# Attention: key low parts on VectorE, query low parts on GpSimd, new keys' probabilities normalised once per four heads

## The chip, the core and the metric

The kernel runs on one core of one Trainium2 chip. A core has TensorE (PE in the profile), VectorE (DVE), ScalarE (ACT), GpSimd (POOL) and SyncE (SP), each with a queue of its own that runs in order and waits on semaphores; DMAs are issued from the queues of SP, ScalarE and GpSimd. The metric is the device time of one execution in microseconds, lower is better. Instructions on different engines run beside each other, and only what an engine waits for joins them.

## What is computed

Two layers over x of 64 x 32 x 512. The first is a small conditional layer and a mixture of low-rank experts, the second a paged attention and a binarised feed-forward layer. The change lies in the attention. Cut to what matters:

```python
q = rope(rmsnorm(x @ Wq.T)); k = rope(rmsnorm(x @ Wk.T)); v = x @ Wv.T    # 32 query heads, 8 key heads of 128
kc = k_cache[block_table].reshape(bsz, 512, 8, 128)       # 16 pages of 32 keys; vc likewise
k_all, v_all = concatenate([kc, k], 1), concatenate([vc, v], 1)           # 512 cached + 32 new keys
scores = einsum('bqhd,bkhd->bhqk', q, repeat(k_all, 4)) / sqrt(128)
scores = where(valid, scores, -1e30)
o = einsum('bhqk,bkhd->bqhd', softmax(scores), v_all)
```

## The kernel before

The program runs in stages, each with its own block of engine programs: tables, sessions, layer0, projections, attention, output_ffn. The change is inside attention alone (lines 879 to 1317); the stages before it write the queries qT, the new keys kTn and the new values vn to DRAM, and attention leaves oT there for output_ffn.

Attention goes over 64 batch elements, 8 key heads each, one head being a step: 512 steps in 16 groups of 32 (STEPS), of which the middle 14 are a loop. The 4 query heads of a key head with 32 positions each fill 128 partitions. For each head:

- ScalarE rounds the keys of the head, 512 cached and 32 new columns, to the matmul's shorter format (high, L1162, tile khi). GpSimd subtracts that from the keys to get what the rounding lost (low, L1049, tile klo). Queries are split the same way, half a batch element (4 heads, 512 columns) at a time: qhi on ScalarE (L1153), qlo on VectorE (queries, L1234).
- TensorE makes the scores of 544 keys in two halves, each of three products: high by high, high by low, low by high (scores, lines 48 to 50 through split3, tile psS).
- VectorE adds the mask, scales and takes the extreme in one instruction (least, L1257, an instruction that also has a read of its accumulator), writing p_sb and negm.
- ScalarE takes the exponential and its sum (exps, L1169).
- VectorE takes the reciprocal (L1267) and multiplies the 512 cached columns by it in place (norm, L1269), then the 32 new columns into pn_sb (norm_new, L1274).
- TensorE transposes the four 128-column pieces of p_sb (L1103); ScalarE copies them out of PSUM (L1183, tile pT); TensorE multiplies them with the values (products, L1118, tile psO). After every fourth head (G4) one transpose takes the new probabilities of four heads together (L1098 into psN, copied at L1179 to pTn), and products multiplies them with the new values vnew (L1125).
- VectorE copies four heads' output out of PSUM (output, L1283) and ScalarE's queue sends it (L1219).

The order is written out by hand. In step l TensorE does the scores of head l + 5 (AHEAD), the transposes of head l + 2 (TURNED) and the products of head l. ScalarE does the exponential of l + 4, the high part of l + 8 (SPLIT) and the copies of l + 2, the copies first in every fourth step, where it also starts on the next queries. VectorE does the norm of l + 3 and the score reduction of l + 5, then, where due, an output copy, the next mask (L1242) and the next queries' low parts. GpSimd does the low part of l + 8 and, in the first four steps of a batch element, gathers a quarter of the next element's values each (L1042), for which it first copies row numbers (L1034).

Keys, values and queries are double-buffered by batch element. The SP queue, for each element, waits until all eight low parts of the element in the buffer are made (klo_ready), reads 16 page numbers into registers, issues 16 page loads (L981), the new keys (L983) and the queries (L987), and then waits until TensorE is done with the element before and loads the new values (L996). p_ready tells TensorE that a head's probabilities are normalised: before, it is given by norm_new, which comes after the wait for the scores (scores_done).

## Time and profile before

| | |
|---|---|
| median of 3 runs | 2778.72 us (2777.34 to 2780.63) |
| profiled execution, span | 2776.6 us |
| TensorE busy | 2513.6 us, 91% |
| VectorE busy | 1894.9 us, 68% |
| ScalarE busy | 1593.2 us, 57% |
| GpSimd busy | 1446.8 us, 52% |
| DMA | 484.72 MB, mean 175 GB/s |

These are shares of the whole span. Attention takes the slices 14 to 33 of the 40, roughly from 888 to 2300 us, and has its own shares, which windows inside it give. A matmul's end is modelled, so that the start-to-start spacing says more than its duration; VectorE's and ScalarE's records also overlap the next start a little. "Idle before, <-X" names what ended the idle time of an engine. In a timeline, records of one line that follow each other without idle time are merged, and xN counts them.

### The profile page before, as it was taken

To read this page: it belongs to the slowest core of one execution; us is meant where nothing else is said; L and a number is where in the kernel's file an instruction comes from. 1 tells how busy PE (TensorE), PEld (TensorE's weight loads), DVE (VectorE), ACT (ScalarE), POOL (GpSimd) and SP (SyncE) were. 2 spreads that over 40 slices of the span, in tenths; PEclk is the share of its full clock that TensorE was granted. 3 is DMA by queue.
4 is the path that set the end of the run, shared out by engine and by line. 5 is a ranking of instruction groups with operands and counts; after the bars stand their busy time and mean duration, and the time that the engine had idled before them with its cause. 6 is when DMAs were issued, how large, how long until landed. Compare 5 with 4: busy or idle time off the path is not lost. (4 is left out here: it accounts for less than half of the span.)

```text
span 2776.6 us, 56685 instructions
## 1 busy us (share of the span) xinstructions
PE 2513.6 (91%) x16162; PEld 2177.5 (78%) x16162; DVE 1894.9 (68%) x4176; ACT 1593.2 (57%) x4495; POOL 1446.8 (52%) x1236
## 2 busy tenths in 40 slices
PE   6999999999988888888888888888888888999998
PEld 4555877877876888888888888888888886777776
DVE  6434555555512899999999999999999996232221
ACT  2224666666633777777777777777777775222221
POOL 6402777776721666666666666666666660101011
PEclk9999999999998999999999999999999999999999
DMA  3211333333343677777777777777777774323230
GB/s 114 80 57 57 96 97 107 94 94 110 94 148 116 237 250 253 258 253 253 241 245 252 250 258 259 242 240 249 253 259 252 257 272 173 112 78 111 78 110 22
DMA packets 366640, 484.72 MB, mean 175 GB/s; under 512 B 35552, under 2 KB 274400, under 8 KB 363888
## 3 DMA queue, kind: packets, MB, share of 16 engines
q1 hardware_dynamic: 310768, 315.59, 34.2%
q0 software_dynamic: 37376, 134.76, 14.2%
q10 hardware_dynamic: 18432, 33.56, 3.1%
q8 instruction: 34, 0.56, 0.1%
q14 instruction: 30, 0.25, 0.0%
HBM read 391.50 MB, written 92.27 MB: 174 GB/s over the span
## 5 line engine op out<-in xcount | busy, mean ns | idle before, releaser
L1049 POOL TENSOR_TENSOR klo<-kst,khi 128x544 fp32r<-128x544 f32 x512 | 688.3, 1345 | 377.8 <-ACT khi L1162 375.4
L1169 ACT ACTIVATE p_sb<-p_sb,negm 128x544 f32<-128x544 f32 x512 | 381.3, 745 | 336.7 <-DVE negm L1257 317.2
L1118 PE MATMUL psO<-pT,vst 128*128 128x128 f32 x4096 | 542.4, 276 | 0.0
L1118 PEld LDWEIGHTS psO<-pT,vst 128*128 128x128 f32 x4096 | 499.2, 192 | 0.0
L1103 PE MATMUL psTp<-ident,p_sb 128*128 128x128 f32 x2048 | 317.8, 278 | 165.4 <-DVE pn_sb L1274 165.4
L1269 DVE TENSOR_SCALAR p_sb<-p_sb,rtot 128x512 f32<-128x512 f32 x512 | 420.7, 822 | 18.2
L1103 PEld LDWEIGHTS psTp<-ident,p_sb 128*128 128x128 f32 x2048 | 233.0, 141 | 198.3 <-DVE pn_sb L1274 193.0
L1257 DVE CUSTOM_DVE_ANT_0 p_sb<-psS,mask 128x544 f32<-128x544 f32 x512 | 364.0, 711 | 0.9 <-PE psS L50 0.6
L48 PE MATMUL psS<-khi,qhi 128*128 128x272 f32 x1024 | 340.5, 333 | 16.2 <-POOL klo L1049 16.1
L1162 ACT ACTIVATE khi<-kst 128x544 fp32r<-128x544 f32 x512 | 330.6, 646 | 1.5 <-DMA kst<-kTn_dram 1.5
L48 PE MATMUL psP<-whi,xThi 128*128 128x512 f32 x768 | 315.7, 411 | 12.5 <-ACT stage L833 8.8
L1183 ACT ACTIVATE pT<-psTp 128x512 f32<-128x512 f32 x512 | 297.9, 582 | 14.5 <-PE psTp L1103 9.9
L50 PE MATMUL psP<-whi,xTlo 128*128 128x512 f32 x768 | 302.5, 394 | 0.0
L49 PE MATMUL psP<-wlo,xThi 128*128 128x512 f32 x768 | 301.9, 393 | 0.0
L50 PE MATMUL psS<-khi,qlo 128*128 128x272 f32 x1024 | 297.9, 291 | 0.0
L49 PE MATMUL psS<-klo,qhi 128*128 128x272 f32 x1024 | 296.4, 289 | 0.0
L1274 DVE TENSOR_SCALAR pn_sb<-p_sb,rtot 128x32 f32<-128x32 f32 x512 | 285.5, 558 | 7.0 <-PE psS L50 6.9
L1042 POOL DMA_INDIRECT vst<-v_dram,rows x252 | 243.0, 964 | 79.9 <-POOL rows L1034 49.1
L714 POOL TENSOR_TENSOR straight<-straight,crossed 128x512 f32<-128x512 f32 x160 | 209.3, 1308 | 138.6 <-DVE crossed L856 138.6
L789 ACT ACTIVATE squares<-psP 128x128 f32<-128x128 f32 x640 | 167.9, 277 | 190.2 <-PE psP L50 190.1
L1474 POOL TENSOR_TENSOR att<-att,bias 128x512 f32<-128x512 f32 x16 | 20.6, 1287 | 440.6 <-DVE att L1683 440.6
L48 PE MATMUL psW<-wohi,oThi 128*128 128x512 f32 x512 | 206.6, 404 | 8.9 <-DVE wolo L1638 8.9
(186 smaller groups left out, 4827.8 us busy)
## 6 DMA issues: line engine op xcount, KB each, us to landing
kst<-kT_dram SPq DMA_DIRECT2D x1024, 128.0 KB
qT_dram<-stage SPq DMA_DIRECT2D x128, 256.0 KB, 2.3
qst<-qT_dram SPq DMA_DIRECT2D x64, 512.0 KB, 6.2
oT_dram<-oT ACTq DMA_DIRECT2D x128, 256.0 KB, 5.0
raw<-oT_dram SPq DMA_DIRECT2D x32, 1024.0 KB, 6.1
wraw<-wqkv_dram SPq DMA_DIRECT2D x12, 1024.0 KB, 5.0
kTn_dram<-stage SPq DMA_DIRECT2D x32, 256.0 KB, 2.3
vn_dram<-stage SPq DMA_DIRECT2D x32, 256.0 KB, 2.0
```

The costliest lines, as they stand in the source:

```text
L48: pe.matmul(out, lhs[0], rhs[0], start=start, stop=False)
L49: pe.matmul(out, lhs[0], rhs[1], start=False, stop=False)
L50: return pe.matmul(out, lhs[1], rhs[0], start=False, stop=stop)
L1049: nc.gpsimd.tensor_tensor(klo[:, h, :].rearrange("p (k n) -> p k n", n=PSIZE), kst[i][:, :, h, :], khi[:, h, :].rearrange("p (k n) -> p k ...
L1103: mm = pe.transpose(psT[l % 2][:, c * P:(c + 1) * P], p_sb[:, l % NH, c * P:(c + 1) * P], t["ident"][:])
L1118: mm = pe.matmul(out[:, l % G4, :], vst[i][:, c, h * HD:(h + 1) * HD], pT[l % 4][:, c * P:(c + 1) * P], start=(l % G4 == 0 and c == 0), st ...
L1162: nc.scalar.activation(khi[:, h, :].rearrange("p (k n) -> p k n", n=PSIZE), kst[i][:, :, h, :], ACT.Copy)\
L1169: nc.scalar.activation(p_sb[:, h, :], p_sb[:, h, :], ACT.Exp, bias=negm[:, h:h + 1], scale=-1.0, accum_out=tot[:, h:h + 1]).then_inc(e_rea ...
L1183: nc.scalar.activation(pT[l % 4][:], psT[l % 2][:], ACT.Copy).then_inc(pT_ready, 1)
L1257: nc.vector.tensor_tensor_reduce(out=p_sb[:, h, :].rearrange("p (k n) -> p k n", k=2), in0=psS[l % 2][:, :, 0:HW], in1=mask[i][:].rearrang ...
L1269: nc.vector.tensor_scalar(p_sb[:, h, 0:L], p_sb[:, h, 0:L], rtot[:, h:h + 1], None, ALU.mult)
L1274: nc.vector.tensor_scalar(pn_sb[:, h, :], p_sb[:, h, L:W], rtot[:, h:h + 1], None, ALU.mult)\
```

## The change

Four things change, all in attention. The keys' low parts (low) go from GpSimd to VectorE, which makes that of head l + 7 at the end of its part of step l, after the score reduction. The queries' low parts (queries) go from VectorE to GpSimd, ahead of the gathers of the steps 1 and 4 of an element. The new keys' probabilities, normalised so far by one instruction of 32 columns per head, are normalised by one of 4 x 32 columns behind every fourth head, with the four reciprocals broadcast; it has a semaphore of its own, pn_ready, for which TensorE waits before its transpose, and p_ready is now given by the norm of the 512 columns. And the wait for the next scores (scores_done) moves from between the two normalisations to between reciprocal and norm.

```diff
--- before.py
+++ after.py
@@ -940,6 +940,7 @@
         e_ready = sem("a_e_ready")
         r_ready = sem("a_r_ready")
         p_ready = sem("a_p_ready")
+        pn_ready = sem("a_pn_ready")
         pT_mm = sem("a_pT_mm")
         pT_ready = sem("a_pT_ready")
         pTn_mm = sem("a_pTn_mm")
@@ -1042,24 +1043,25 @@
                 nc.gpsimd.indirect_dma_start(vst[i][:, c, :], None, d["v"],
                                              bass.IndirectOffsetOnAxis(rows[i][:, c:c + 1], 0)).then_inc(v_in[i], 16)
 
-            def low(g, l):
-
-                m, i, h = g * STEPS + l, l // NH % 2, l % NH
-                pool.wait_ge(khi_ready, m + 1)
-                nc.gpsimd.tensor_tensor(klo[:, h, :].rearrange("p (k n) -> p k n", n=PSIZE), kst[i][:, :, h, :],
-                                        khi[:, h, :].rearrange("p (k n) -> p k n", n=PSIZE).bitcast(F32), ALU.subtract)\
-                    .then_inc(klo_ready, 1)
-
-            for l in range(SPLIT):
-                low(0, l)
+            def queries(g, j, k):
+
+                b, i = g * BT + j, j % 2
+                pool.wait_ge(qhi_ready, b * 2 + k + 1)
+                half = slice(k * G4 * ROWS, (k + 1) * G4 * ROWS)
+                nc.gpsimd.tensor_tensor(qlo[i][:, half], qst[i][:, half], qhi[i][:, half].bitcast(F32), ALU.subtract)\
+                    .then_inc(qlo_ready, 1)
+
+            queries(0, 0, 0)
+            queries(0, 0, 1)
             values(0, 1, True)
             for c in range(1, CH):
                 gather(1, c)
 
             def group(g, last):
                 for l in range(STEPS):
-                    if l + SPLIT < STEPS or not last:
-                        low(g, l + SPLIT)
+                    if l // NH + 1 < BT or not last:
+                        if l % NH in (1, 4):
+                            queries(g, l // NH + 1, l % NH // 4)
                     if (l // NH + 1 < BT or not last) and not zero(g * STEPS + l, NH):
                         if l % NH == 0:
                             values(g, l // NH + 1)
@@ -1094,6 +1096,7 @@
                 if l % G4 == G4 - 1:
 
                     pe.wait_ge(s_ready, m + 1 if last and l == STEPS - 1 else m + 3)
+                    pe.wait_ge(pn_ready, g * QUADS + l // G4 + 1)
                     first = l % NH - G4 + 1
                     pe.transpose(psN, pn_sb[:, first:first + G4, :].rearrange("p h s -> p (h s)"),
                                  t["ident"][:]).then_inc(pTn_mm, 1)
@@ -1226,13 +1229,13 @@
 
         @block.vector
         def _(dve):
-            def queries(g, j, k):
-
-                b, i = g * BT + j, j % 2
-                dve.wait_ge(qhi_ready, b * 2 + k + 1)
-                half = slice(k * G4 * ROWS, (k + 1) * G4 * ROWS)
-                nc.vector.tensor_tensor(qlo[i][:, half], qst[i][:, half], qhi[i][:, half].bitcast(F32), ALU.subtract)\
-                    .then_inc(qlo_ready, 1)
+            def low(g, l):
+
+                m, i, h = g * STEPS + l, l // NH % 2, l % NH
+                dve.wait_ge(khi_ready, m + 1)
+                nc.vector.tensor_tensor(klo[:, h, :].rearrange("p (k n) -> p k n", n=PSIZE), kst[i][:, :, h, :],
+                                        khi[:, h, :].rearrange("p (k n) -> p k n", n=PSIZE).bitcast(F32), ALU.subtract)\
+                    .then_inc(klo_ready, 1)
 
             def cached_keys(g, j):
 
@@ -1260,19 +1263,21 @@
                                                scalar=BIG, op0=ALU.add, op1=ALU.min,
                                                accum_out=negm[:, h:h + 1]).then_inc(s_ready, 1)
 
-            def norm(g, l):
+            def norm(g, l, scored):
 
                 m, h = g * STEPS + l, l % NH
                 dve.wait_ge(e_ready, m + 1)
                 nc.vector.reciprocal(rtot[:, h:h + 1], tot[:, h:h + 1]).then_inc(r_ready, 1)
+                if scored:
+                    scores_done(g, l + 2)
                 dve.wait_ge(r_ready, m + 1)
-                nc.vector.tensor_scalar(p_sb[:, h, 0:L], p_sb[:, h, 0:L], rtot[:, h:h + 1], None, ALU.mult)
-
-            def norm_new(g, l):
-
-                h = l % NH
-                nc.vector.tensor_scalar(pn_sb[:, h, :], p_sb[:, h, L:W], rtot[:, h:h + 1], None, ALU.mult)\
+                nc.vector.tensor_scalar(p_sb[:, h, 0:L], p_sb[:, h, 0:L], rtot[:, h:h + 1], None, ALU.mult)\
                     .then_inc(p_ready, 1)
+                if l % G4 == G4 - 1:
+                    four = slice(h - G4 + 1, h + 1)
+                    nc.vector.tensor_tensor(pn_sb[:, four, :], p_sb[:, four, L:W],
+                                            rtot[:, four].unsqueeze(2).to_broadcast([P, G4, S]), ALU.mult)\
+                        .then_inc(pn_ready, 1)
 
             def output(g, q):
 
@@ -1285,33 +1290,31 @@
 
             nc.vector.memset(mask[0][:, L:W], 0.0)
             nc.vector.memset(mask[1][:, L:W], 0.0).then_inc(mask_ready, 1)
-            queries(0, 0, 0)
             cached_keys(0, 0)
-            queries(0, 0, 1)
+            low(0, 0)
+            low(0, 1)
             for l in range(AHEAD):
                 if l > 1:
-                    norm(0, l - 2)
-                    norm_new(0, l - 2)
-                scores_done(0, l)
+                    norm(0, l - 2, True)
+                else:
+                    scores_done(0, l)
                 least(0, l)
+                low(0, l + 2)
 
             def group(g, last):
                 for l in range(STEPS):
                     ahead = l + AHEAD < STEPS or not last
                     if l + AHEAD - 2 < STEPS or not last:
-                        norm(g, l + AHEAD - 2)
-                        if ahead:
-                            scores_done(g, l + AHEAD)
-                        norm_new(g, l + AHEAD - 2)
+                        norm(g, l + AHEAD - 2, ahead)
                     if ahead:
                         least(g, l + AHEAD)
+                    if l + AHEAD + 2 < STEPS or not last:
+                        low(g, l + AHEAD + 2)
                     if l % G4 == 0 and not zero(g * STEPS + l):
                         output(g, l // G4 - 1)
                     if l // NH + 1 < BT or not last:
                         if l % NH == 2:
                             cached_keys(g, l // NH + 1)
-                        if l % NH in (1, 4):
-                            queries(g, l // NH + 1, l % NH // 4)
 
             groups(dve, group)
             output(NG - 1, QUADS - 1)
```

## Rows read from the trace of the kernel before

**Rows 1.** Page, part 2: busy tenths in 40 slices of the span.
```profile
PE   6999999999988888888888888888888888999998
DVE  6434555555512899999999999999999996232221
```

**Rows 2.** Window: length; PE, PEld, DVE, ACT, POOL busy (instructions); clock, DMA share, GB/s.
```profile
1400.00:1700.00 300.00, 263.85 (x2213) 255.95 (x2212) 286.60 (x615) 220.53 (x493) 202.06 (x177) 1.00 0.72 248
```

**Rows 3.** Waits of PE, 950 to 2300 us: total us, times, longest.
```profile
PE psTp L1103 <- DVE pn_sb L1274: 162.7, 123, 1.9
```

**Rows 4.** Timeline of PE, one period: start, us, line, operation, idle before.
```profile
1494.79 0.37 PE L48 MATMUL psS<-khi,qhi 128*128 128x272 f32 x1
...
1495.63 0.60 PE L1103 MATMUL psTp<-ident,p_sb 128*128 128x128 f32 x4
...
1496.88 0.37 PE L48 MATMUL psS<-khi,qhi 128*128 128x272 f32 x1
...
1499.07 0.37 PE L48 MATMUL psS<-khi,qhi 128*128 128x272 f32 x1
...
1506.59 0.66 PE L1103 MATMUL psTp<-ident,p_sb 128*128 128x128 f32 x4 [1.36 <-DVE pn_sb L1274]
...
1512.49 0.66 PE L1103 MATMUL psTp<-ident,p_sb 128*128 128x128 f32 x4 [1.27 <-DVE pn_sb L1274]
...
1513.80 0.37 PE L48 MATMUL psS<-khi,qhi 128*128 128x272 f32 x1
...
1516.78 0.37 PE L48 MATMUL psS<-khi,qhi 128*128 128x272 f32 x1
```

**Rows 5.** Timeline of DVE from 1500 us, the same columns.
```profile
1500.41 1.42 DVE L1269 TENSOR_SCALAR p_sb<-p_sb,rtot 128x512 f32<-128x512 f32 x1
...
1502.54 1.78 DVE L1242 TENSOR_SCALAR mask<-key_no,cached 128x512 f32<-128x512 f16 x1
...
1504.83 1.71 DVE L1274 TENSOR_SCALAR pn_sb<-p_sb,rtot 128x32 f32<-128x32 f32 x1
...
1507.75 0.22 DVE L1274 TENSOR_SCALAR pn_sb<-p_sb,rtot 128x32 f32<-128x32 f32 x1
1507.89 0.71 DVE L1257 CUSTOM_DVE_ANT_0 p_sb<-psS,mask 128x544 f32<-128x544 f32 x1
...
1508.54 0.68 DVE L1283 COPY oT<-psO 128x512 f32<-128x512 f32 x1
...
1510.50 0.15 DVE L1267 RECIPROCAL rtot<-tot 128x1 f32<-128x1 f32 x1
1510.68 0.49 DVE L1269 TENSOR_SCALAR p_sb<-p_sb,rtot 128x512 f32<-128x512 f32 x1
...
1521.60 0.69 DVE L1234 TENSOR_TENSOR qlo<-qst,qhi 128x512 fp32r<-128x512 f32 x1 [0.68 <-ACT qhi L1153]
```

**Rows 6.** Tile mask, 800 to 1000 us (min/median/max ns); page, part 5.
```profile
L1242 DVE TENSOR_SCALAR mask<-key_no,cached x6: 483/1772/1781, 886.1 to 996.7; 128x512 f32<-128x512 f16 x6
L714 POOL TENSOR_TENSOR straight<-straight,crossed 128x512 f32<-128x512 f32 x160 | 209.3, 1308 | 138.6 <-DVE crossed L856 138.6
```

**Rows 7.** Tile kst from 1480 to 1550 us; timeline of POOL.
```profile
L1049 POOL TENSOR_TENSOR klo<-kst,khi x26: 1317/1346/1364, 1480.7 to 1549.7; 128x544 fp32r<-128x544 f32 x26
...
1502.67 1.35 POOL L1049 TENSOR_TENSOR klo<-kst,khi 128x544 fp32r<-128x544 f32 x1
```

**Rows 8.** Timeline of the SP queue: DMA issues.
```profile
1489.83 0.33 SPq L987 DMA_DIRECT2D qst<-qT_dram  x1
1495.21 2.87 SPq L996 DMA_DIRECT2D vnew<-vn_dram  x4
...
1512.56 0.33 SPq L987 DMA_DIRECT2D qst<-qT_dram  x1
```

**Rows 9.** DMA issues, 1400 to 2000 us: KB each, median us to landing.
```profile
qst<-qT_dram SPq DMA_DIRECT2D x28, 512.0 KB, 6.2
```

**Rows 10.** Windows within one period, columns as in rows 2.
```profile
1505.00:1510.00 5.00, 3.64 (x31) 3.37 (x31) 4.96 (x10) 2.84 (x9) 3.75 (x4) 1.00 1.02 369
```

## The prediction

> **What bounds the kernel now.** I read from coarse to fine. The page's slices [rows 1] show one long stage, attention, in slices 14 to 33 of 40, in which TensorE stands at 8 and VectorE at 9 tenths. A window inside it [rows 2] gives TensorE 263.9, VectorE 286.6, ScalarE 220.5 and GpSimd 202.1 of 300 us at a granted clock of 1.00, the level of 2.4 GHz: VectorE is the full engine and TensorE has 12% idle. The view of waits [rows 3] says for whom TensorE waits: 162.7 us for the normalised new keys' probabilities of VectorE, its only entry. So what VectorE does per head sets the pace, and TensorE stands right behind it.
>
> The stage repeats every 8 heads (one batch element; I call it a period). In TensorE's order of time [rows 4] the score blocks that open a period start at 1494.79 and 1516.78: 21.99 us, and 64 of them are 1407 us. In it TensorE waits 1.36 + 1.27 = 2.63 us (1506.59 and 1512.49), both times for VectorE, so that 19.36 us are left. The shortest steps give a floor: 1494.79 to 1496.88 is a plain head (2.09), the next (2.19) has the transpose of the new probabilities, 1513.80 to 1516.78 has the new values' products (2.98). 8 x 2.09 + 2 x 0.10 + 2 x 0.89 = 18.7 us.
>
> VectorE's order of time [rows 5] shows why it is full. A record there ends some 0.08 after the next one's start (the norm of 1510.68 lasts 0.49, and the 32 columns at 1507.75 last 0.22 with the next start 0.14 later), so I count durations less 0.08. Left alone a head costs: reciprocal 0.19 (1510.50 to 1510.68, with its semaphore), norm of 512 columns 0.41 (1510.68), norm of 32 new columns 0.14 (1507.75), score reduction 0.65 (1507.89 to 1508.54): 1.39. A copy of outputs is 0.60 (1508.54), a half of the queries' low parts 0.60 (1521.60), the mask about 0.40 (its shortest record is 483 ns [rows 6]). Per period that is 8 x 1.39 + 2 x 0.60 + 2 x 0.60 + 0.40 = 13.9 us. It takes 21.99 with 0.68 of idle [rows 5], so 7.4 us go elsewhere, and the rows show where: while GpSimd makes a key's low part [rows 7], the norm takes 1.34 (1500.41), the mask 1.70 (1502.54) and the 32 columns 1.63 (1504.83). 7.4 / 8 is 0.92 us lost per GpSimd subtraction, and the most that a row shows is 1.63 - 0.14 = 1.49. GpSimd isn't the bound, but it holds VectorE up.
>
> **The change part by part, per period.**
> Removed from VectorE: 8 norms of 32 columns (8 x 0.14 = 1.1) and two halves of the queries (1.2). Added: 8 key subtractions of 544 columns, 0.60 x 544/512 = 0.64 each, 5.1 in all, and two norms of 4 x 32 columns, which no row shows; between the 32 columns' 0.14 and the 512 columns' 0.60 I take 0.21 each (0.60 less 384 columns at 0.40/384), 0.4. VectorE alone is then 8 x (0.19 + 0.41 + 0.65 + 0.64) + 0.4 + 1.2 + 0.4 = 17.1 us.
> GpSimd keeps two subtractions of 512 columns; the same form took 1308 ns in the projections [rows 6]. They replace eight of 1346 [rows 7]. Each can still hold up VectorE: by 0 (it falls where VectorE waits for scores), by 0.92 as now, or by 1.49. I take 0.92: 1.8, with 0.2 for the small copy of row numbers. VectorE: 19.1 us (17.1 to 20.3).
> The normalisation now waits for the scores of the head five ahead before its 512 columns, for its reciprocal and the scores wait changed places. Behind that wait on VectorE's queue stand norm, reduction and the key subtraction, about 1.7 us. TensorE gives these scores first in its step, some 0.85 in [rows 4]; the norm is done at 1.3, and TensorE needs it one step later at 2.09 + 0.85 = 2.9. So it is covered by 1.6 us; with that cover gone every lost microsecond falls on TensorE.
> The key subtraction waits for ScalarE's high part of the same head. ScalarE's work stays: 220.5 of 300 us [rows 2], 16.2 a period, 2.5 under the floor. It issues that high part one step before it is wanted, and I cost the wait at nothing; it hides behind VectorE's wait for scores.
> TensorE gets one more wait, for the group norm, once in four heads; VectorE does this norm right behind the fourth, a step before TensorE's transpose. Nothing, while VectorE is less than a step late.
> GpSimd's gathers come a little earlier, as fewer subtractions stand ahead of them; its 202.1 of 300 us, 14.8 a period, lose 8 x 1.35 and get 2 x 1.31: 6.6, a third of its queue.
> The SP queue waits for the eighth key subtraction before it loads the next pages. Its issue stream runs from vnew at 1495.21 (2.87 long) over the pages to the queries at 1512.56, 0.33 long [rows 8]: 17.7 us, under the floor by 1.0. The subtraction used to be ready before the vnew issues ended (0.42 + 2.87 = 3.3 into the period); now it ends about 0.84 + 0.41 + 0.21 + 0.65 + 0.64 = 2.8 into it. Nothing, with 0.5 us of cover.
> Queries of the element after next: issued 17.8 us into the period, 17.0 in the one before (1489.83 against 1472.80) [rows 8], landed 6.2 later in the median [rows 9]: 23.2 to 24.0. ScalarE comes to them in the second step of the next period, at about P + 4.2 = 23.6. Then its high part, by the 0.68 that VectorE waited for one (1521.60) [rows 5], and 1.31 on GpSimd in place of 0.60 on VectorE: ready at 25.6 to 26.0. TensorE wants them with the score block of the fourth step of the next period, P + 6.4 (2.09 + 2.19 + 2.09 [rows 4]), which is 25.8 at P = 19.4. There is no margin, and this sets P at 19.2 to 19.6 by itself.
> Transfers: they come in a burst, with a share of 1.02 in the window of 1505 to 1510 [rows 10]. But a period holds 22 x 0.72 = 15.8 us of transfer time [rows 2], and 19.4 can take that.
>
> **Sum.** TensorE 18.7 to 19.4, VectorE 19.1, query chain 19.2 to 19.6: three limits within half a microsecond, which rarely add up without loss, so I take the upper one of TensorE, P = 19.4. The profiled execution spans 2776.6 us against a median of 2778.7 (2777.3 to 2780.6), 2.1 outside it that stay. 64 x (22.0 - 19.4) = 166 less: 2778.7 - 166.4 = 2612.3.
>
> **A rule weighed against the rows.** GpSimd's key subtractions last between 1317 and 1364 ns whatever VectorE runs, and the mask, which began 0.13 before one (1502.54 against 1502.67), was still the one that waited [rows 5, 7]: as the trace has it GpSimd isn't held up. The Trainium skill (SBUF — State Buffer, on the shared port pair) says that the pair of VectorE and GpSimd is locked for a whole instruction by whichever starts first, the other blocking fully. By that rule a half of the queries on GpSimd would sometimes stand behind VectorE's new subtraction, and this speaks against the move; it is the first rival.
>
> **Rivals.**
> 1. GpSimd's query subtraction is itself held for one VectorE subtraction, 0.64. The query chain is then 26.2 and P = 26.2 - 6.5 = 19.7: 2778.7 - 64 x 2.3 = 2631. Against it the constant durations in rows 7.
> 2. VectorE stays the bound, each GpSimd subtraction costing 1.49 as the worst now: P = 20.3, 2670. For it: with 19.1 of 19.4 us filled nothing absorbs a delay. Against it: it has two such collisions where it had eight.
> 3. The query chain becomes the bound. If VectorE runs 1.0 us late at a period's start, the SP queue starts its loads later by that: queries ready at 27.0, P = 27.0 - 6.5 = 20.5, 2683. For it the 0.5 us of cover; against it that gathers get out of the loads' way.
> 4. Slower: the queues close a ring. VectorE's key subtraction waits for ScalarE's high part, that stands behind ScalarE's copies of the transposes, those behind TensorE's transposes, those behind VectorE's norm. Serially scores 0.84, norm 0.41, transposes 0.60 [rows 4], ScalarE's head 16.2/8 = 2.0 and the subtraction 0.64 are 4.5 us. If it closes in the two steps of a period with new transposes and the others take 2.4, P = 2 x 4.5 + 6 x 2.4 = 23.4, 1.4 above now: 2868. It decides from a VectorE wait for the high parts of 2.6 us a period. Against it: ScalarE has 2.5 us a period to spare and works a step ahead.
>
> **Chances.** Forecast (P 18.8 to 19.9) 63%; rival 1, 6%; rival 2, 12%; rival 3, 13%; rival 4, 3%; anything else 3%, of which 2 within 0.2% of now. The range runs from P = 18.8, 2574, to P = 20.7, 2696, somewhat past rivals 2 and 3, each of which could be worse than priced. Faster by over 0.2% (5.6 us, about what a measurement of this kernel can tell from no change) 95%, within it 2%, slower 3%.
>
> **What the profile after would show.** Score blocks that open a period 19.4 us apart. TensorE's wait for VectorE's new probabilities down from 162.7 us to under 40. VectorE's norm records near 490 ns in the mean, key subtraction near 720, GpSimd under 8 us busy in a period. If rival 2: TensorE waits for norms and VectorE has no idle. Rival 3: TensorE's score blocks wait for the queries' low parts on GpSimd, and those for a landing. Rival 4: VectorE idle for the high parts. I am wrong in kind if the norm stays above 700 ns with GpSimd idle, for then the collisions were not what stretched it.

## The result

The changed kernel takes 2708.6 us in the median of 4 runs (2706.8 to 2712.8), the kernel before 2778.0 (4 runs beside them); the ratio is 0.9748, 95% interval 0.9734 to 0.9761. The profiled execution spans 2708.2 us. That is 69 us less, where 166 were forecast, and outside the range of 2574 to 2696: right in direction, far too large in size.

The page's slices of the changed kernel, as [rows 1]; attention is again the long stage:

```profile
PE   6999999999989899999999999999999998999998
DVE  5434555555520898898888988889888986222321
```

The same window as [rows 2], with the length, the busy time of PE, PEld, DVE, ACT and POOL, then clock, DMA share and GB/s:

```profile
1400.00:1700.00 300.00, 279.02 (x2300) 271.24 (x2299) 261.07 (x642) 235.55 (x512) 99.51 (x100) 0.98 0.76 260
```

GpSimd fell from 202.1 to 99.5 of 300 us, TensorE rose from 263.9 to 279.0, and VectorE fell from 286.6 to 261.1. So the collisions went, as forecast, but TensorE still lacks 21 of 300 us, and now VectorE has idle time too. The waits of TensorE (as [rows 3]) and of VectorE from 950 to 2200 us, with total, times and longest:

```profile
PE psS L1101 <- DVE negm L1260: 64.9, 70, 4.0
PE psTp L1106 <- DVE p_sb L1274: 2.4, 8, 0.4
...
DVE rtot L1270 <- issue: 39.1, 13, 4.3
DVE p_sb L1274 <- PE psS L50: 24.3, 49, 1.2
DVE klo L1236 <- issue: 23.6, 13, 2.4
DVE p_sb L1274 <- DVE rtot L1270: 15.3, 69, 0.5
```

The 162.7 us of [rows 3] are 2.4, and 2.4 over the window of [rows 3] up to 2300 us too. In their place stands a wait that the prediction never named: the transpose of the new probabilities (L1101) writes beside the scores of the odd heads and waits for the score reduction of the head two further (s_ready, m + 3). The program had this wait before as well, where it cost nothing that the view shows. And VectorE has 39.1 + 23.6 = 62.7 us of "issue", idle time in which it waited for nothing that the profile shows, in 13 + 13 places of up to 4.3 us.

Two successive periods of the changed kernel in TensorE's order of time, as [rows 4], each opened by its score block: a long one, from 1482.08 to 1505.95, and a plain one, from there to 1526.00.

```profile
1482.08 0.37 PE L48 MATMUL psS<-khi,qhi 128*128 128x272 f32 x1
...
1487.38 0.47 PE L1101 MATMUL psS<-ident,pn_sb 128*128 128x128 f32 x1 [2.22 <-DVE negm L1260]
...
1505.95 0.37 PE L48 MATMUL psS<-khi,qhi 128*128 128x272 f32 x1
...
1526.00 0.37 PE L48 MATMUL psS<-khi,qhi 128*128 128x272 f32 x1
```

The plain period is 20.05 us (before 21.99, forecast 19.4). One in four is long, 23.5 to 25.0 in 13 turns; this one is 23.87. Here is VectorE inside it (timeline, idle time in brackets):

```profile
1485.54 0.16 DVE L1270 RECIPROCAL rtot<-tot 128x1 f32<-128x1 f32 x1 [2.57 <-issue]
...
1489.45 0.72 DVE L1236 TENSOR_TENSOR klo<-kst,khi 128x544 fp32r<-128x544 f32 x1 [2.31 <-issue]
```

It stood for 2.57 and 2.31 us with nothing to wait for that the profile shows. One in four periods is one in each turn of the loop of 32 heads, and a queue of the DMA engines does something once per turn too. Part 3 of the page lists the queues with packets, MB and share of time. This is the row of q14, which carries instructions, in the kernel before and then in the changed one:

```profile
q14 instruction: 30, 0.25, 0.0%
```

```profile
q14 instruction: 95, 0.78, 0.1%
```

65 more packets of 8192 bytes, five in each of the 13 turns that hold a long period; two of the five were taken at 1483.51 and 1487.65, inside the two stalls above. That q14 is VectorE's is read from the runs: it changes with VectorE's program alone, and the other instruction queue, q8, has 34 packets in every run. The changed kernel fetches instructions in every turn, and the one before did not.

### The profile page after: what moved, and what is told of

Its sections match the earlier page's. It is cut to its first block and busy times, and to the rows that moved or that the text cites. A ratio compares the mean times of both kernels' runs of the same rounds, so it can differ in the third digit from the quotient of the medians.

```text
span 2708.2 us, 56370 instructions
## 1 busy us (share of the span) xinstructions
PE 2530.7 (93%) x16162; PEld 2193.7 (81%) x16162; DVE 1730.2 (64%) x4176; ACT 1618.6 (60%) x4495; POOL 940.8 (35%) x852
## 5 line engine op out<-in xcount | busy, mean ns | idle before, releaser
L1236 DVE TENSOR_TENSOR klo<-kst,khi 128x544 fp32r<-128x544 f32 x512 | 468.6, 915 | 29.9 <-issue 23.6
L1274 DVE TENSOR_SCALAR p_sb<-p_sb,rtot 128x512 f32<-128x512 f32 x512 | 260.5, 509 | 96.2 <-PE psS L50 29.4
L1106 PE MATMUL psTp<-ident,p_sb 128*128 128x128 f32 x2048 | 311.5, 275 | 2.5 <-DVE p_sb L1274 2.4
L1043 POOL DMA_INDIRECT vst<-v_dram,rows x252 | 256.2, 1017 | 97.4 <-POOL rows L1035 49.2
L714 POOL TENSOR_TENSOR straight<-straight,crossed 128x512 f32<-128x512 f32 x160 | 209.2, 1308 | 138.8 <-DVE crossed L856 138.8
L1106 PEld LDWEIGHTS psTp<-ident,p_sb 128*128 128x128 f32 x2048 | 243.7, 142 | 6.1 <-DVE p_sb L1274 4.8
L1051 POOL TENSOR_TENSOR qlo<-qst,qhi 128x512 fp32r<-128x512 f32 x128 | 170.5, 1332 | 221.3 <-ACT qhi L1156 220.3
L48 PEld LDWEIGHTS psS<-khi,qhi 128*128 128x128 f32 x1024 | 197.0, 192 | 49.0 <-DVE klo L1236 21.1
L1035 POOL COPY rows<-vrows 128x4 int32 (+1 forms) x63 | 18.8, 298 | 567.5 <-PE psO L1128 567.5
```

What stands on the lines that cost most here:

```text
L48: pe.matmul(out, lhs[0], rhs[0], start=start, stop=False)
L1043: nc.gpsimd.indirect_dma_start(vst[i][:, c, :], None, d["v"], bass.IndirectOffsetOnAxis(rows[i][:, c:c + 1], 0)).then_inc(v_in[i], 16)
L1106: mm = pe.transpose(psT[l % 2][:, c * P:(c + 1) * P], p_sb[:, l % NH, c * P:(c + 1) * P], t["ident"][:])
L1236: nc.vector.tensor_tensor(klo[:, h, :].rearrange("p (k n) -> p k n", n=PSIZE), kst[i][:, :, h, :], khi[:, h, :].rearrange("p (k n) -> p k ...
L1274: nc.vector.tensor_scalar(p_sb[:, h, 0:L], p_sb[:, h, 0:L], rtot[:, h:h + 1], None, ALU.mult)\
```

## Two theories

Theory F: VectorE's loop no longer stays where VectorE reads its instructions and is fetched anew in every turn, which costs some 4 us in each of 14 turns; the rest of the gap to the forecast is in the plain period. Theory H, for that period: VectorE is still the full engine at 20.05 us, because of what the moved wait and the two subtractions of GpSimd cost it. Against them stand: the cost of the turn belongs to the branch or another engine; TensorE's wait at L1101, or the transfers, set the 20.05.

## Experiments on the fetches

All shift, shorten or lengthen VectorE's program only. A turn has 261 records on VectorE in the kernel before and 287 in the changed one. New are 32 key subtractions, 8 group norms and 32 waits that are instructions by themselves (EVENT_SEMAPHORE): the wait for the scores now meets the one for the reciprocal on one instruction, the norm, and one of the two becomes an instruction. Gone are 32 norms of new columns and 8 query subtractions; the remaining difference of 6 is register arithmetic.

**e1_half_turn**: VectorE's loop turns every 16 heads.

```diff
+            STEPS, QUADS, BT, NG = 2 * NH, 2 * NH // G4, 2, B // 2
+
+            def groups(eng, body):
+                body(0, False)
+                with eng.Fori(1, NG - 1) as g:
+                    body(g, False)
+                body(NG - 1, True)
```

> The changed kernel with VectorE's loop in attention turning every 16 heads instead of every 32; all instructions and waits of a head stay. Theory F (each turn of VectorE's loop has 287 records, more than stay on the chip, and is fetched anew, 3.6 to 4.6 us in each of 14 turns): the fetches and the 4 us periods go, all periods stand at 20.05 us, 2708.6 - 14 x 4 = 2652 us (2642 to 2662). Rival (the cost belongs to the turn of the loop itself, the branch): twice the turns, twice the cost, 2765 us. Rival (the long periods come of the SP queue or a transfer at the turn of the other engines): unchanged, 2709 us.

Measured: 2668.6 us, ratio to before 0.9594 (0.9578 to 0.9610). 147 records per turn, 27 packets in q14, 0.2 us of "issue" idle time. Periods stand at 20.0 with every second at 20.3 or 20.5: the period with a turn is some 0.4 us longer even without fetches, and that is why it is 2669, above the range, and not 2652. Twice the turns at a fraction of the cost: it isn't the branch.

**e2_before_longer**: the kernel before with a redundant wait per head.

```diff
+                dve.wait_ge(mask_ready, 1)
                 dve.wait_ge(e_ready, m + 1)
                 nc.vector.reciprocal(
```

> The kernel before with one more wait per head on VectorE, on a semaphore that has long been given, ahead of the reciprocal: 293 records per turn instead of 261, no other work. Theory F: fetches of instructions appear in every turn and, as VectorE is the bound there, 14 x 4 us: 2778 + 56 = 2834 us, and up to 0.05 us for each of the 512 waits, 2860 at most. Rival (the long periods come from what was moved, not from the length): no period over 22.5, 2778 to 2804 us.

Measured: 2779.9 us, ratio 1.0001 (0.9991 to 1.0011), 31 packets. 292 records per turn, five more than the changed kernel, and nothing is fetched in the turns. Theory F as I stated it, by length, is refuted.

**e3_shifted**: 32 memsets of one column ahead of the changed kernel's loop.

```diff
+            for k in range(32):
+                nc.vector.memset(shift[:, k:k + 1], 0.0)
             groups(dve, group)
```

> The changed kernel with 32 one-column memsets on VectorE ahead of its attention loop, once: the loop is as long but begins 32 instructions later. Theory F by length alone: nothing but the memsets' 3 us, 2708 to 2713 us with the 4 us periods as they were. Rival (it is where the loop lies that matters): the long periods shrink or go, 2650 to 2690 us.

Measured: 2663.8 us, ratio 0.9580 (0.9562 to 0.9598). The loop is as long as in the changed kernel and lies 32 records further on, and the fetches are gone:

```profile
q14 instruction: 30, 0.25, 0.0%
```

45 us hang on where the loop lies. Every fourth period, the one with the turn, is still 20.5 where the others are 20.05. I counted, from the first record of attention's block on VectorE, where each loop begins and ends: before 236 to 497, changed 248 to 535 (fetching), e2 271 to 563, e3 280 to 567. That gave theory G: the program comes in pieces of 8192 bytes, which are 128 instructions if one is 64 bytes and each leaves one record; a turn that touches three of them stays, one that touches four is fetched anew. It predicts positions, and three kernels tried it.

**e5_before_fetching**: e2 with 98 memsets, to make the fast-turning kernel before fetch.

```diff
+                dve.wait_ge(mask_ready, 1)
                 dve.wait_ge(e_ready, m + 1)
...
+            for k in range(98):
+                nc.vector.memset(shift[:, k:k + 1], 0.0)
             groups(dve, group)
```

> The kernel before with the redundant wait per head as in e2 (292 records a turn) and 98 one-column memsets on VectorE ahead of the attention loop, once. By records of the attention block the loop then lies at 369 to 661, where the changed kernel's was at 248 to 535 (fetched anew in each turn), e2's at 271 to 563 and e3's at 280 to 567 (not fetched anew). Theory G (what counts is how many 128-instruction pieces of 8192 bytes the turn touches, three stay and four don't): from the four kernels a piece begins between 1 and 23 records behind 248, so that 369 to 661 touches four: fetches in every turn, 14 x 4 us, 2780 + 56 + 9 for the memsets, 2835 to 2855 us. Rival (the fetches belong to the changed kernel's instructions): 2780 to 2790 us, no period over 22.6.

Measured: 2798.2 us, ratio 1.0069 (1.0052 to 1.0086).

```profile
q14 instruction: 97, 0.79, 0.1%
```

The fetches are there, in a kernel that has nothing of the change: 97 packets, and periods of 23.4 us once per turn where the others have 22.0. The sign and the place are as forecast, the size isn't: 1.4 us a turn where I had 4, and 2798 us lies below the range of 2835 to 2855. The traces show one difference: from 950 to 2200 us VectorE stands once in a turn of e5, ahead of the reciprocal ("issue", 29.4 us in 12 places), and twice in a turn of the changed kernel (39.1 and 23.6 us, above). Why the one stall costs the period less than its own length wasn't tried.

**e13_shifted_128** and **e14_shifted_12**: the changed kernel with 128 and with 12 memsets.

```diff
+            for k in range(128):
+                nc.vector.memset(shift[:, k:k + 1], 0.0)
             groups(dve, group)
```

> The changed kernel with 128 one-column memsets on VectorE ahead of its attention loop, where e3 had 32: the loop at 376 to 663. Theory G (pieces of 128 instructions, four of them touched as at 248): the fetches are back, some 55 to 60 pieces of 8192 bytes, one long period in four, 2708 + 10 for the memsets = 2712 to 2726 us. Rival (any shift away from 248 cures it): 2664 + 5 = 2662 to 2680 us and no fetches.

> The same with 12 memsets: the loop at 260 to 547. By theory G a boundary lies 1 to 23 records behind 248; if within 12 of it there are no fetches and about 2662 us, if further the fetches stay and about 2710 us. Both fit the theory; an intermediate time doesn't.

Measured: 2718.5 us (2 runs, 2715.2 and 2721.9) with 128, 2663.0 us (one run) with 12. The rows of q14, with 128 and with 12:

```profile
q14 instruction: 96, 0.79, 0.1%
```

```profile
q14 instruction: 30, 0.25, 0.0%
```

128 further, the fetches are back; 12 further they are away. That puts a boundary 1 to 12 records behind 248, and all eight kernels agree with pieces of 128 and three that stay. The stalls say the same by themselves: the first records behind them are number 251 and 260 in the changed kernel and 379 and 388 in e13, each 128 further. In e5 the loop begins 19 records ahead of 388, where the changed kernel has 12 up to 260, and the second stall is the one that is missing there; that the piece has landed by then is argued, not tried. The Trainium skill (Runtime: NRT & Kernel Launch, on instruction fetch) has a window of two pages of 16 KiB, 256 instructions each, and says that a taken branch to a target outside it forces a fetch; the kind of stall agrees with these runs, the size does not. With pages of 256 either 248 to 535 or 369 to 661 and 376 to 663 would touch only two, whichever way the boundary falls, and all three were fetched.

## Experiments on the plain period

**e4_turned_last**: TensorE does the transpose of the new probabilities, with its wait, behind the head's four other transposes.

```diff
                 pe.wait_ge(p_ready, m + 1)
+                if not zero(m, 2):
+                    pe.wait_ge(pT_ready, m - 1)
+                for c in range(CH):
+                    mm = pe.transpose(psT[l % 2][:, c * P:(c + 1) * P], p_sb[:, l % NH, c * P:(c + 1) * P], t["ident"][:])
+                mm.then_inc(pT_mm, 1)
                 if l % G4 == G4 - 1:
...
-                if not zero(m, 2):
-                    pe.wait_ge(pT_ready, m - 1)
-                for c in range(CH):
-                    mm = pe.transpose(psT[l % 2][:, c * P:(c + 1) * P], p_sb[:, l % NH, c * P:(c + 1) * P], t["ident"][:])
-                mm.then_inc(pT_mm, 1)
```

> The changed kernel with the transpose of the new probabilities behind the head's four other transposes instead of ahead of them (0.44 us later, the wait for the score reduction with it). Theory N (TensorE's wait for the reduction there, 64.9 us in the stage, sets part of the 20.05): the wait falls by 0.44 us in each quad where it exceeds that, 0.4 to 0.8 us a period, 25 to 45 us less, 2664 to 2684 us. Rival (VectorE is full, and what TensorE doesn't wait for here it waits for elsewhere): 2703 to 2710 us.

Measured: 2718.7 us (2712.8 to 2726.0), ratio 0.9783 (0.9761 to 0.9806), 10 us above the changed kernel, which neither forecast had. The wait of L1101 (now L1106) fell from 64.9 to 2.4 us, and TensorE waited 26.9 us for the norm, 12.4 us for the keys' low parts and 10.9 us for the queries' instead. So it was a symptom: VectorE is behind, and TensorE meets that wherever it looks first.

**e6_keys_only**: e1 with the queries' low parts back on VectorE, GpSimd without a subtraction.

```diff
-                        if l % NH in (1, 4):
-                            queries(g, l // NH + 1, l % NH // 4)
...
+                        if l % NH in (1, 4):
+                            queries(g, l // NH + 1, l % NH // 4)
```

The first pair of lines stood in GpSimd's program, the second stands in VectorE's, as before the change.

> e1 with the queries' low parts left on VectorE, so that GpSimd has no subtraction at all: the keys' move and the group norm alone. Theory H (VectorE is full at 20.05 us a period, of which 1.6 are collisions of its key subtraction with GpSimd's two query subtractions, against 1.2 that they cost on VectorE itself): 0.3 to 0.7 us less a period, 2668.6 less 20 to 45, 2624 to 2649 us. Rival (TensorE or the transfers set the 20.05): 2665 to 2672 us. Rival (VectorE is full and the collisions fell into its idle time): 1.2 us more a period, 2745 us.

Measured: 2639.1 us (2631.7 to 2643.4), ratio 0.9499 (0.9483 to 0.9514): 29 us under e1, in the range of theory H. The subtraction of the keys shows what it was spared (groups by line, 1200 to 2000 us: busy us, mean ns, idle before), first in the changed kernel, then in e6:

```profile
L1236 DVE TENSOR_TENSOR klo<-kst,khi 128x544 fp32r<-128x544 f32 x303 | 277.5, 916 | 18.4 <-issue 18.4
```

```profile
L1247 DVE TENSOR_TENSOR klo<-kst,khi 128x544 fp32r<-128x544 f32 x326 | 234.7, 720 | 0.0
```

That is 0.20 us for each of eight, 1.6 us a period, against 1.2 us for the two halves of queries on VectorE itself. Moving the queries to GpSimd cost more than it saved.

**e7_wait_behind_norm**: e1 with the scores wait behind the norm; a memset of one column carries it where there is no group norm.

```diff
                 nc.vector.reciprocal(rtot[:, h:h + 1], tot[:, h:h + 1]).then_inc(r_ready, 1)
-                if scored:
-                    scores_done(g, l + 2)
                 dve.wait_ge(r_ready, m + 1)
...
+                if scored:
+                    scores_done(g, l + 2)
                 if l % G4 == G4 - 1:
...
+                elif scored:
+                    nc.vector.memset(hold[:, h:h + 1], 0.0)
```

> e1 with the wait for the next scores behind the norm, as before the change; in the heads without a group norm a one-column memset carries it. Theory H: reciprocal to norm goes from 0.29 to 0.19 us, 0.8 less a period, and six memsets of 0.07 come in: 0.4 less, 2668.6 - 26 = 2643 us (2630 to 2655). Rival (the moved wait cost nothing, as the prediction had it): 2668 to 2695 us.

Measured: 2643.1 us (2637.7 to 2646.0), ratio 0.9501 (0.9486 to 0.9517): 25.5 us under e1, as forecast. VectorE's timeline gives the step, reciprocal to norm, in the changed kernel (both have what they need) and in e7:

```profile
1509.53 0.16 DVE L1270 RECIPROCAL rtot<-tot 128x1 f32<-128x1 f32 x1
1509.82 0.49 DVE L1274 TENSOR_SCALAR p_sb<-p_sb,rtot 128x512 f32<-128x512 f32 x1
```

```profile
1501.35 0.15 DVE L1279 RECIPROCAL rtot<-tot 128x1 f32<-128x1 f32 x1
1501.54 1.31 DVE L1281 TENSOR_SCALAR p_sb<-p_sb,rtot 128x512 f32<-128x512 f32 x1
```

That is 0.29 against 0.19 us, start to start. The norm of 1.31 in e7 is one that met GpSimd. e7 still has waits that are instructions by themselves, but they stand behind the norm and pass while it runs (the one at 1501.67, between the norm of 1501.54 and the reduction of 1502.78).

**e8_moves_only**: e1 without the group norm, head by head as before.

```diff
-                if scored:
-                    scores_done(g, l + 2)
                 dve.wait_ge(r_ready, m + 1)
-                nc.vector.tensor_scalar(p_sb[:, h, 0:L], p_sb[:, h, 0:L], rtot[:, h:h + 1], None, ALU.mult)\
-                    .then_inc(p_ready, 1)
-                if l % G4 == G4 - 1:
...
+                nc.vector.tensor_scalar(p_sb[:, h, 0:L], p_sb[:, h, 0:L], rtot[:, h:h + 1], None, ALU.mult)
+                if scored:
+                    scores_done(g, l + 2)
+                nc.vector.tensor_scalar(pn_sb[:, h, :], p_sb[:, h, L:W], rtot[:, h:h + 1], None, ALU.mult)\
+                    .then_inc(p_ready, 1)
```

> e1 with the new probabilities normalised head by head as before, the wait between the two norms again: the two moves without the group norm. Theory H: eight norms of 0.14 instead of two of 0.20, 0.75 more, and reciprocal to norm 0.19 instead of 0.29, 0.8 less: no difference, 2660 to 2677 us. Rival (the group norm gives its 0.7 us a period, as the prediction had it): 2668.6 + 45 = 2714 us.

Measured: 2659.3 us (2657.1 to 2660.2), ratio 0.9564 (0.9548 to 0.9580), 9 us under e1: the group norm together with the wait ahead of it, as the change has them, costs a little. The group norm is worth 16 us when the wait is put right (e7 against e8).

**e9_keys_wait_behind** and **e10_keys_alone**: e6 with e7's edit, and the keys' move with nothing else of the change.

> e6 and e7 together: keys' low parts and queries' on VectorE, group norm, the wait for the scores behind the norm, VectorE's loop of 16 heads. Theory H (VectorE alone set both gains): 18.9 us of VectorE's work a period, now at TensorE's own floor of 18.8: 15 to 20 us less than e6, 2619 to 2625 us. Rival (in e6 TensorE, at 290 of 300 us, and the transfers, at a share of 0.87, are already the bound): 2634 to 2644 us, as e6.

> The keys' low parts moved to VectorE and nothing else of the change (queries' low parts stay on VectorE, new probabilities normalised head by head, the scores wait between the two norms), with the loop of 16 heads: theory H puts VectorE at 19.2 us a period, 0.1 under e6: 2630 to 2642 us, that is the whole of the change's gain and more from one of its three edits. Rival (queries' move or group norm carry part of the gain): 2655 us or more.

Measured: 2647.2 us (2643.9 to 2650.4), ratio 0.9527 (0.9511 to 0.9543), and 2638.3 us (2635.7 to 2653.8), ratio 0.9508 (0.9473 to 0.9542). e10 came as forecast: one of the four parts of the change gives all of its gain, and more (2638 us against 2669 for e1, whose loop turns as often). e9 did not: it is no faster than e6, rather slower. VectorE isn't the bound any more. e9's periods scatter from 18.7 to 24.6, and ScalarE's waits (950 to 2200 us) point at why:

```profile
ACT khi L1161 <- DMA kst<-kTn_dram: 141.9, 53, 7.4
```

ScalarE waits for the keys to land. In the SP queue's order of time the page loads begin 9.4 us after the loads of the new values do, although these last 2.9:

```profile
1423.43 2.86 SPq L998 DMA_DIRECT2D vnew<-vn_dram  x4
1432.87 8.47 SPq L983 DMA_DIRECT2D kst<-kT_dram  x16
```

Between them stand two loads into registers, at the line that reads the page numbers. In e9 they are these (1100 to 2000 us, ns min/median/max), 6.0 us together by the medians; in the kernel before the medians are 842 and 2453 ns, 3.3 us.

```profile
L980 SPq TENSOR_LOAD <-table_dram_ptr x46: 1074/2652/4990, 1108.6 to 1996.5; - x46
L980 SPq TENSOR_LOAD <-table_dram x45: 1734/3322/4987, 1111.8 to 1978.9; - x45
```

**e11_pages_ahead**: e9, with the SP queue reading the next element's 16 page numbers before it waits to load the new values. **e12_before_pages_ahead**: the same edit alone on the kernel before.

```diff
                 if not zero(b):
-                    sp.load(pages, d["table"].rearrange("(o n) -> o n", o=1)[:, bass.ds(b * NPP, NPP)])
                     for k in range(NPP):
...
                 sp.dma_start(qst[i][:], ...).then_inc(q_in[i], 16)
+                if not (isinstance(b, int) and b == B - 1):
+                    sp.load(pages, d["table"].rearrange("(o n) -> o n", o=1)[:, bass.ds((b + 1) * NPP, NPP)])
```

> e9 with the SP queue reading the 16 page numbers of the next element before it waits to load the new values, instead of after: the page loads can start some 3 to 4 us earlier in a period. Theory K (e6, e9 and e10 are held up by the landing of the keys, for which ScalarE waited 141.9 us in e9, since the loads start too late): that wait goes, and the period comes to TensorE's 18.8 to 19.0: 2647 less 25 to 45, 2602 to 2622 us. Rival (the transfers themselves, at a share of 0.88, are the bound): 2640 to 2648 us.

> The kernel before with the same edit of the SP queue alone. VectorE is the bound there and no engine waits for a landing (1.5 us in all): 2775 to 2783 us, no change. Rival (the start of the loads mattered before the change too): under 2770 us.

Measured: 2570.6 us (2565.9 to 2572.3), ratio 0.9244 (0.9227 to 0.9260), and 2777.6 us, ratio 0.9992 (0.9982 to 1.0002). SP queue, ScalarE's wait and the window of e11:

```profile
1425.50 2.89 SPq L998 DMA_DIRECT2D vnew<-vn_dram  x4
1428.74 8.99 SPq L981 DMA_DIRECT2D kst<-kT_dram  x16
...
ACT khi L1161 <- DMA kst<-kTn_dram: 11.3, 16, 3.2
...
1400.00:1700.00 300.00, 300.00 (x2605) 300.00 (x2604) 292.30 (x851) 267.99 (x580) 72.61 (x80) 1.00 0.86 295
```

The page loads begin 3.2 us after the new values' instead of 9.4, the wait falls from 141.9 to 11.3 us, and every period but the seventh (19.6) and the last few is 18.7 us, with TensorE busy for 300.00 of 300 us. It is the floor that the prediction read from the shortest steps, 18.7. The time is 31 us below the forecast range: the expectation had the loads start 3 to 4 us earlier, and they start 6.2 earlier. The transfers at a share of 0.86 were no bound; when they began was. e12 shows that on the kernel before the same edit is worth nothing, within 0.2%. e11 beats the changed kernel by 138 us and the kernel before by 208.

## Why the prediction was wrong

**What held.** VectorE was the bound, collisions with GpSimd's key subtractions stretched it, and moving them took the stretching away: the norm's mean fell from 825 ns to 499 (151.8 us in 304), the mask's from 1792 to 481, and TensorE's wait for the new probabilities from 162.7 to 2.4 us. The costs of the added work were right: key subtraction 0.64 us start to start (forecast 0.64), group norm 0.20 (0.21). GpSimd is busy 99.5/300 x 21.0 = 7.0 us a period (21.0 is the mean of plain and long ones; 6.6 was worked out). The ring of rival 4 never closed (0.5 us of wait for the high parts). The floor of 18.7 us stood, and e11 reached it.

**The step that was missing.** 166 were forecast and 69 measured, 97 short. The changed kernel at 2708.6 against e3 at 2663.8 is 45 us for instruction fetches, a term that the sum doesn't have. The prediction counted each instruction's time and not its place in the program; the profile of before gave no hint of it, as the loop there was not fetched. It was also blind to the added instructions that waits become. Rivals 2 and 3 stretched the range upwards by other mechanisms, and without the fetches the kernel would have fallen inside it, which would have been luck in part: VectorE did stay the bound, as in rival 2, but with collisions of 0.8 us, not of 1.49, and by a wait that no rival had.

**The step that was mis-sized.** The plain period is 20.05 instead of 19.4, 64 x 0.65 = 42 us; most of the last 10 are the periods with a turn, which stand at 20.5 in e3 as well. The step that failed here is VectorE's sum, 17.1 us alone and 19.1 in all, by two terms. The moved wait was costed by its cover alone (1.6 us ahead of TensorE), and the reciprocal went into the sum at 0.19. With the wait behind it, it is 0.29 to the norm, 0.8 a period, since an instruction stands between them; e7, which takes that back, is 25.5 us faster. The collisions were sized about right, 0.92 for each of two (measured 1.6 for both in the mean), but the prediction took them as the price of a gain, and never set them against what the same subtractions cost on VectorE, 1.2 us; e6 measured 29 us for not moving the queries. In the plain period from 1505.95 on, the two key subtractions that met GpSimd last 1.81 and 1.59 where 0.72 is usual: 17.1 + 0.8 + 2.0 = 19.9, and VectorE's own waits for scores (one of 0.58 there) fill the rest.

**The limits that I called level.** TensorE 19.4, query chain 19.2 to 19.6. The first was too high: 19.36 was the old period less its two marked waits, and 18.7 is what e11 runs at; so the smaller gaps went with VectorE's load too. The second is not shown: no kernel with the queries on GpSimd ran much under 19.5 us a period (e7, where TensorE has no wait for them at all), so whether 19.2 to 19.6 would have been a limit stays open; in the changed kernel TensorE waits for them 0.7 us in all, in e1 6.5. Of rival 3, the SP queue's late start, the changed kernel shows only 23.4 us of waiting for keys. It became the bound in e9, by the landing of the keys, as e11 shows; e6 and e10 have the same wait (110.0 and 115.5 us), but it was not taken out there. Reading the page numbers takes the SP queue's time between the new values and the first page (4.2 us in the kernel before, from 1495.21 + 2.87 to 1502.30), which I saw and added to a stream without asking whether it could be elsewhere.

**The rule weighed** had GpSimd's subtraction held up by VectorE's. This is what the changed kernel shows (tile qlo, 1100 to 2000 us, min/median/max ns):

```profile
L1051 POOL TENSOR_TENSOR qlo<-qst,qhi x85: 1270/1291/1871, 1110.9 to 1996.7; 128x512 fp32r<-128x512 f32 x85
```

The median, 1291, is that of an undisturbed one (1308 in [rows 6]), and the longest is 0.6 more. Mostly it was VectorE that waited, 1.81 instead of 0.72 here:

```profile
1510.86 1.81 DVE L1236 TENSOR_TENSOR klo<-kst,khi 128x544 fp32r<-128x544 f32 x1
```

But the prediction's reading that GpSimd isn't held up was true of the kernel before only. In the changed kernel it is, where VectorE's subtraction starts first, and VectorE's then keeps its time:

```profile
1321.65 0.73 DVE L1236 TENSOR_TENSOR klo<-kst,khi 128x544 fp32r<-128x544 f32 x1 [2.33 <-issue]
1321.72 1.79 POOL L1051 TENSOR_TENSOR qlo<-qst,qhi 128x512 fp32r<-128x512 f32 x1 [4.58 <-ACT qhi L1156]
```

Five of the 85 last over 1.6 us in the changed kernel. In e1 all 89 meet a key subtraction of VectorE in the same window: 44 times VectorE's starts later and lasts 1.56 to 1.83 us, 23 times it starts first and GpSimd's lasts 1.66 to 1.85. In the other 22 VectorE's starts 0.4 us ahead and is still the one that waits, 2.3 us; GpSimd is then in a gather that its subtraction follows at once. The mask and the 32 columns of [rows 5], from which the prediction argued, began during such gathers too (L1042, from 1501.69 and from 1504.18, 0.96 each). So it was an argument from the special case. As a bound the mechanism gives 2631 us, and nothing measured speaks for that: TensorE's waits for the queries' low parts are the 0.7 and 6.5 us above.

## What to carry to other kernels

Work that is moved off a colliding engine has to be priced in both places: two subtractions on GpSimd cost VectorE more time than making them itself. A wait that joins another on one instruction became an instruction here, with time between its neighbours and room in the program. When a loop that was tuned grows, or merely moves, look at the instruction queue's packets and at "issue" idle time once per turn before blaming the data path; some one-column memsets ahead of the loop tell it in one run. And when two engines come level, read what comes next in line, here a register load ahead of the page loads: starting the page loads 6 us earlier was worth 77 us (e11 against e9), and nothing in the kernel before.

## What the hardware showed

A loop of 287 or 292 records on VectorE ran without a fetch at three positions and was fetched anew in each turn at three others, in pieces of 8192 bytes; the positions fit pieces of 128 instructions of which three stay, and repeat after 128 (e13). The stall was 2.57 + 2.31 us on VectorE in one turn and 3.5 to 5 us in the period. The whole time grew by 45 us, 3.4 for each of 13 turns, and in e5 by 1.4 us a turn.

A subtraction on GpSimd and one on VectorE did not run side by side in e1: of 89 that met, the one that started later waited for the other in 67, and VectorE's waited in the 22 in which GpSimd's came directly behind a gather. In the kernel before it was always VectorE that was stretched.

Loading 16 page numbers into the SP queue's registers took 3.3 us in the kernel before and 6.0 in e9, by the medians of its two parts.

The granted clock of TensorE, 1.00 (its level of 2.4 GHz) in the window of the kernel before and of e11, is 0.98 in that of the changed one: after standing for 2.22 us it ran the transpose at 1487.38 in 0.47 us, where 0.27 to 0.30 is usual, and the granted clock of 1482.1 to 1505.9 is 0.93. That is a small part of the 45 us at most. The four long periods in which the clock stayed at 2.4 GHz, such as the one from 1398.36 (1.00, 23.55 us), are 23.8 us in the mean, the nine in which it fell to 1.2 GHz for a while 24.1; nine times 0.3 are 3 us.

What isn't settled: why e5's turns lose less than their one stall, and how the pieces in the chip are replaced.
